# Down weights cast to bf16 in DRAM ahead of the second down part, in a fused attention and FFN layer

### What is the reference?

```python
x = x + layernorm(attn(layernorm(x)))          # q, k, v, softmax, Wo + bo
# the FFN, on z = layernorm(x); HID 4096, INT 8192, LAT 2048
h      = relu(z @ up_w) ** 2
shared = h @ down_w                            # K = 8192
moe    = (z @ fc1_w @ expert_w) * sum(top_k(z @ gate_w, 2))
x = x + layernorm(layernorm_gb(shared + moe @ fc2_w))   # gb: gamma, beta; eps 1e-5
```

### Which lines change?

The weights of the second down part (quads 59 to 66, each of four blocks of 14 x 256 columns) are cast by DRAM-to-DRAM transfers into a new tensor wd_d, as those of the last pass into wl_d already. There are 40 such transfers, one behind the loads of each of quads 0 to 39: the eight of wl first, then 32 of wd_d. From quad 59 on the blocks load from wd_d. hl is loaded after quad 53's first product and no longer after quad 58's fifth; wl[0..4] are loaded ahead of pt(0), without the wait on quad 65's stores; the last pass waits for each wl tile where it first uses it. Some semaphores are merged to make room (onf's into s_cst, gamma's and beta's into gb_ld, f7's and yb's into rb_ld).

```diff
+EARLY = tuple(range(Q_D2, N_QUAD))
+N_CAST = 8 + 4 * len(EARLY)
...
+    wd_d = nc.dram_tensor("wd_d", [len(EARLY), 4, 128, NK * 256], BF16, kind="Internal")
...
+            if q in EARLY:
+                if role == "A11":
+                    g.wait_ge(w_cast, 16 * N_CAST)
+                src = wd_d[EARLY.index(q), 2 * i + j]
             ld, _ = unit_ld(q, role)
             g.dma_start(unit(q, role)[:], src).then_inc(ld, 16)
...
-        def cast_last(k):
-            g.dma_start(wl_d[:, 8 * k:8 * k + 8], WdL[:, 8 * k:8 * k + 8]).then_inc(wl_cast, 16)
+        def cast(k):
+            if k < 8:
+                dst, src = wl_d[:, 8 * k:8 * k + 8], WdL[:, 8 * k:8 * k + 8]
+            else:
+                q, n = EARLY[(k - 8) // 4] - Q_D1, (k - 8) % 4
+                dst = wd_d[(k - 8) // 4, n]
+                src = Wd[q // 8, q % 8, n // 2, n % 2].rearrange("p a b -> p (a b)")
+            g.dma_start(dst, src).then_inc(w_cast, 16)
...
-            if Q_UP + 2 <= q < Q_UP + 10:
-                cast_last(q - Q_UP - 2)
+            if q < 4 * (N_CAST // 4):
+                cast(q)
...
         t.wait_ge(hl_ld, 32)
-        t.wait_ge(wl_ld, 80)
...
                 for k in range(N_HL):
+                    if tc == 0 and (k == 0 or (N_HL * fb + k) % 14 == 0):
+                        t.wait_ge(wl_ld[(N_HL * fb + k) // 14], 16)
...
+        y.wait_ge(u_mm, done(Q_D1 + 2, 1))
+        for th in range(2):
+            y.dma_start(hl[:, th], h_d[th, :, 4 * NK:64]).then_inc(hl_ld, 16)
         y.wait_ge(u_mm, done(Q_D2 - 1, 1))
...
         y.dma_start(dop[1]["B22"][:], h_d[1, :, 3 * NK:4 * NK]).then_inc(d_ld["B22"], 16)
-        for th in range(2):
-            y.dma_start(hl[:, th], h_d[th, :, 4 * NK:64]).then_inc(hl_ld, 16)
...
         z = N_QUAD - 1
-        y.wait_ge(wl_cast, 128)
+        y.wait_ge(w_cast, 16 * N_CAST)
         y.wait_ge(u_mm, done(z, 1))
         load_wl(0)
-        for p in range(4):
-            y.wait_ge(st_st[1][p], 16 * 8)
-        for u in range(2):
-            load_pt(0, u)
...
         y.wait_ge(u_mm, done(z, 7))
         load_wl(4)
+        for p in range(4):
+            y.wait_ge(st_st[1][p], 16 * 8)
+        for u in range(2):
+            load_pt(0, u)
```

More of the change, by code:

```diff
@@ L329, in build_program @@
     d_ld = {r: sem(f"d_ld_{r}") for r in ("B11", "B21", "B12", "B22")}
-    hl_ld, wl_cast, wl_ld, f7_ld = (sem(n) for n in ("hl_ld", "wl_cast", "wl_ld", "f7_ld"))
+    hl_ld, w_cast, rb_ld = (sem(n) for n in ("hl_ld", "w_cast", "rb_ld"))
+    wl_ld = [sem(f"wl_ld{k}") for k in range(5)]
     st_st = [[sem(f"st_st{b}_{p}") for p in range(4)] for b in range(2)]
@@ L333, in build_program @@
     pt_ld = [[sem(f"pt_ld{s}_{u}") for u in range(2)] for s in range(4)]
-    g_ld, b_ld, yb_ld = sem("g_ld"), sem("b_ld"), sem("yb_ld")
+    gb_ld = sem("gb_ld")
     v_sq, v_var, v_sd, z_gam, z_rdy, z_sq, z_var, z_sd, z_c, w_rdy, o_add = (
@@ L338, in build_program @@
     o_st7 = sem("o_st7")
-    s_onf, sq_add, own_sum, own_mm = (sem(n) for n in ("s_onf", "sq_add", "own_sum", "own_mm"))
+    sq_add, own_sum, own_mm = (sem(n) for n in ("sq_add", "own_sum", "own_mm"))
     def tokens(tc):
@@ L509, in pool, with add_rows @@
         add_high(N_QUAD - 2)
-        g.wait_ge(y_st[0], 64)
-        g.wait_ge(y_st[1], 64)
-        for i in range(7):
+        def add_rows(i):
             for u in range(2):
@@ L517, in pool @@
                 g.dma_start(out_d[i, :, f], pt[i % 4][u][:], accum_op=ALU.add).then_inc(o_st[i % 4][u], 16)
+        g.wait_ge(y_st[0], 64)
+        g.wait_ge(y_st[1], 64)
+        for i in range(7):
+            add_rows(i)
     def pe(t):
@@ L594, in pe @@
                     mm.then_inc(qkv_mm, 1)
-        t.wait_ge(s_cst, 48)
+        t.wait_ge(s_cst, 64)
         for dc in range(4, 8):
@@ L600, in pe @@
         r_columns((2, 3), 2)
-        t.wait_ge(s_onf, 16)
+        t.wait_ge(s_cst, 64)
         for j in range(4):
@@ L1177, in result @@
                 else:
-                    v.wait_ge(f7_ld, 64)
+                    v.wait_ge(rb_ld, 64)
                     v.tensor_add(held[:], psp[:, bank], held[:])
@@ L1331, in z_row @@
         def z_row(i):
-            def times_gamma(u):
-                return v.scalar_tensor_tensor(pt[i % 4][u][:], pt[i % 4][u][:], e(i, 2), gam[u][:],
-                                              ALU.subtract, ALU.mult)
             v.wait_ge(vv_ev, 8 * i + 8)
@@ L1347, in z_row @@
             if i == 0:
[L1348 to L1351, removed]
+                v.wait_ge(gb_ld, 64)
+            for u in range(2):
+                v.scalar_tensor_tensor(pt[i % 4][u][:], pt[i % 4][u][:], e(i, 2), gam[u][:],
+                                       ALU.subtract, ALU.mult).then_inc(z_gam, 1)
             v.wait_ge(v_sd, i + 1)
@@ L1355, in z_row @@
             for u, f in pieces(i):
-                v.wait_ge(z_gam, 2 * i + (u + 1 if i < 7 else 1 + u // 2))
+                v.wait_ge(z_gam, 2 * i + 1 + f.start // 2048)
                 b0 = f.start % 2048
@@ L1395, in dve @@
                 v_evict(i, range(7, 8))
-        v.wait_ge(yb_ld, 32)
+        v.wait_ge(rb_ld, 96)
         for u, f in pieces(7):
@@ L1415, in stats @@
             if bi == 0:
-                s.wait_ge(s_cst, 48)
+                s.wait_ge(s_cst, 64)
             s.activation(t_rep[:], t_rep[:], AF.Sqrt, bias=epsc).then_inc(st_sd, 1)
@@ L1664, in sp @@
         y.dma_start(cs[:], cst[:]).then_inc(s_cst, 16)
-        y.dma_start(onf[:], ones_f[:]).then_inc(s_onf, 16)
+        y.dma_start(onf[:], ones_f[:]).then_inc(s_cst, 16)
         y.wait_ge(t_mm, 16)
@@ L1719, in sp @@
             y.wait_ge(st_st[0][p], 16 * st_uses(N_QUAD - 1))
-            y.dma_start(st[0][p][:], pa_d[2 * p:2 * p + 2, :, f7].rearrange("a p f -> p a f")).then_inc(f7_ld, 16)
+            y.dma_start(st[0][p][:], pa_d[2 * p:2 * p + 2, :, f7].rearrange("a p f -> p a f")).then_inc(rb_ld, 16)
         def load_wl(k):
             n = (14, 14, 14, 14, 8)[k]
-            y.dma_start(wl[k][:], wl_d[:, 14 * k:14 * k + n]).then_inc(wl_ld, 16)
+            y.dma_start(wl[k][:], wl_d[:, 14 * k:14 * k + n]).then_inc(wl_ld[k], 16)
         def load_pt(i, u):
@@ L1750, in sp @@
         load_wl(4)
+        for p in range(4):
+            y.wait_ge(st_st[1][p], 16 * 8)
+        for u in range(2):
+            load_pt(0, u)
         y.wait_ge(u_mm, done(z, 3))
         for u in range(2):
-            load_row(gam, gam_d, u, g_ld)
+            load_row(gam, gam_d, u, gb_ld)
         for u in range(2):
@@ L1756, in sp @@
         for u in range(2):
-            load_row(bet, bet_d, u, b_ld)
+            load_row(bet, bet_d, u, gb_ld)
         for i in range(2, 8):
@@ L1764, in sp @@
                 y.wait_ge(y_st[1], 64)
-            y.dma_start(pt[0][u][:], out_d[7, :, 2048 * u:2048 * u + 2048]).then_inc(yb_ld, 16)
+            y.dma_start(pt[0][u][:], out_d[7, :, 2048 * u:2048 * u + 2048]).then_inc(rb_ld, 16)
         for u, f in pieces(7):
             y.wait_ge(o_add, u + 1)
-            y.wait_ge(yb_ld, 32)
+            y.wait_ge(rb_ld, 96)
             y.dma_start(out_d[7, :, f], pt_at(3, f)).then_inc(o_st7, 16)
```

### Where does the old version spend its time?

How to read it: one execution, slowest core, us unless ns; L and a number is a source line. 1 busy time by engine, 2 the same in 40 slices (tenths; PEclk the granted TensorE clock), 3 DMA queues, 4 the chain that set the end, 5 groups by cost and what they waited for, 6 DMA issues and landing times.

```text
span 3086.2 us, 46781 instructions; the slowest of 8 cores (3070.6 to 3086.2 us)
## 1 busy us (share of the span) xinstructions
PE 2932.9 (95%) x18936; PEld 1823.6 (59%) x18936; DVE 1209.4 (39%) x1553; ACT 612.8 (20%) x963; POOL 268.0 (9%) x421
## 2 busy tenths in 40 slices
PE   6899999999999999999999999999999987999785
PEld 2368445864444444444444444588888876888532
DVE  3597100041774233333333334554322324322288
ACT  2223100122760111111111111222111100111066
POOL 1000000000000011100000000000101101101000
PEclk9999999999999999999999999999999998999897
DMA  9784664332585469975555557577788797788979
GB/s 160 118 139 66 99 111 76 60 51 82 181 256 83 82 103 151 156 128 104 103 107 115 117 107 179 101 172 181 138 134 140 127 219 125 126 140 138 272 182 214
DMA packets 96019, 412.24 MB, mean 134 GB/s; under 512 B 9664, under 2 KB 10048, under 8 KB 78656
## 3 DMA queue, kind: packets, MB, share of 16 engines
q0 software_dynamic: 67728, 289.50, 56.8%
q1 hardware_dynamic: 28080, 119.75, 11.9%
HBM read 553.98 MB, written 106.95 MB: 214 GB/s over the span
## 4 chain that ended last, share of the span: by engine, by line
PE 81%; DMA 9%; DVE 5%; issue 2%; DVEq 1%; ACT 1%; POOL 0%; SPq 0%; ACTq 0%; POOLq 0%
PE psp L755 30%; PE psp L766 24%; PE psp L535 10%; PE psp L544 7%; DMA ud<-Wd 5%; PE psp L759 3%; DMA out<-xs 3%; PE psp L669 2%; PE psp L648 2%; PE psp L591 1%; DMA xc<-xb 1%; DVE pt L1328 1%; DVEq L1354 1%; DMA wl<-wl_d 1%; DVE xc L934 1%
## 5 line engine op out<-in xcount | busy, mean ns | idle before, releaser
L755 PE MATMUL psp<-hid,un 128*128 128x512 bf16 x2496 | 553.0, 380 | 0.0
L755 PE MATMUL psp<-h_t,un 128*128 128x512 bf16 x1872 | 416.8, 379 | 2.7 <-ACT tA L1535 2.7
L755 PEld LDWEIGHTS psp<-hid,un 128*128 128x128 bf16 x2496 | 244.5, 98 | 295.4 <-issue 1.9
L766 PE MATMUL psp<-ud,d_B 128*128 128x256 bf16 x3584 | 396.8, 273 | 0.0
L766 PEld LDWEIGHTS psp<-ud,d_B 128*128 128x128 bf16 x3584 | 350.7, 98 | 40.6
L766 PE MATMUL psp<-ud,d_T 128*128 128x256 bf16 x2688 | 305.3, 276 | 40.5 <-DVE d_T L1225 24.6
L755 PEld LDWEIGHTS psp<-h_t,un 128*128 128x128 bf16 x1872 | 183.1, 98 | 223.7 <-issue 3.1
L766 PEld LDWEIGHTS psp<-ud,d_T 128*128 128x128 bf16 x2688 | 265.8, 99 | 75.6 <-issue 41.7
L535 PE MATMUL psp<-xc,w 128*128 128x512 bf16 x896 | 199.9, 385 | 8.1 <-DVE xc L934 8.1
L1552 ACT ACTIVATE tB<-psp 128x512 f32<-128x512 f32 x79 | 47.3, 598 | 708.2 <-PE psp L755 351.1
L1160 DVE TENSOR_TENSOR tA<-psp,tA 128x512 f32<-128x512 f32 x64 | 44.3, 692 | 328.7 <-ACT tA L1566 264.1
(11 more groups left out here) (204 smaller groups left out, 3043.8 us busy)
## 6 DMA issues: line engine op xcount, KB each, us to landing
un<-Wup POOLq DMA_DIRECT2D x128, 512.0 KB, 8.1
ud<-Wd POOLq DMA_DIRECT2D x64, 896.0 KB, 16.3
un<-Wf POOLq DMA_DIRECT2D x60, 512.0 KB, 8.2
pa_d<-st POOLq DMA_DIRECT2D x60, 512.0 KB, 26.2
xc<-xb POOLq DMA_DIRECT2D x16, 1024.0 KB, 50.4
xs<-xn SPq DMA_DIRECT2D x8, 2048.0 KB, 10.8
out<-xs SPq DMA_DIRECT2D x8, 2048.0 KB, 15.4
h_d<-hst SPq DMA_DIRECT2D x64, 256.0 KB, 9.1
```

The lines of the kernel that those rows point to most:

```text
L755: mm = t.matmul(psp[:, bank], w[:, 128 * c:128 * c + 128], x[:, c], start=(fresh and c == 0), stop=(c == 15), skip_group_check=True)
L766: mm = t.matmul(psp[:, bank, 256 * jj:256 * jj + 256], x[:, c, tok:tok + 128], w[:, 256 * c:256 * c + 256], start=(fresh and c == 0 and jj ...
```

### What were the times without the change?

| | before |
|---|---|
| profiled execution | 3087.69 us |
| span of the slowest core, page | 3086.2 us (cores: 3070.6 to 3086.2) |
| TensorE busy | 2932.9 us, 95% |
| second down part and last pass | about 2540 to 3086 us |
| TensorE, 2330 to 2670 us | busy 309.33 of 340.00 us, granted clock 0.95, DMA share 0.84 |
| TensorE, 2780 to 2950 us | busy 149.77 of 170.00 us, granted clock 0.93, DMA share 0.89 |
| ud<-Wd, 2300 to 3086 us | 48 loads, 896.0 KB each, median 20.7 us to landing |
| gam<-gam_d, bet<-bet_d | median 14.8 and 23.4 us to landing |
| the last pass | starts at 2919.19 us; its first 64 matmuls take 16.11 us; first row's gamma step at 2937.99 us |

### What was expected?

TensorE was taken to run products back to back and stop only for operands. Gains of 20, 13, 6 and some 7 us, together 46, less 2 for casts, gave 44 us: 3045 us, 8 times in 10 between 3034 and 3060.

### Did it help?

The kernel now needs 1.1% less time.

The kernel took 3052.8, 3053.3 and 3056.2 us against 3085.5 to 3090.7 us before: ratio 0.9892, 95% interval 0.9878 to 0.9906, so 1.1% or some 33 us (29 to 38) faster. All times here are of executions in which no half of the chip ran at a lower clock than the other.

The account below looks back on a forecast made before the run.

Parts of the forecast that it names:

- The stop at the change of parts: Before the second down part: of TensorE's 24.6 us wait for d_T, 20 us expected back.
- The waits on combined weights: Down parts: of 15.9 us in four TensorE waits, 13 us expected back, about one wait lying in the first part.
- The wait before the last pass: Before the last pass: of 11.4 us waiting for its weights, 6 back, as bet's broadcast needs 23.4 us to land.
- The clock: TensorE's granted clock, 0.95 over 2330 to 2670 us, fell after the stops; some 7 us expected back.
- The casts: First 40 quads: 32 more casts taken as hidden, 0 to 6 us lost in the first quads, 2 us booked.
- The strongest way to the other side: Casts delay loads by 2 us in 32 more quads: 64 us against 46, 3107 us; slower by over 0.2%: 0.03.

### Why was the prediction mostly right?

**The main cause.** The kernel stopped where the software queue, which carries the weight blocks and the down parts' stores, was behind. At the change of parts it got four fp32 blocks and four accumulating stores within 8 us, and the last block needed 49.03 us to land; VectorE, which works in order, could then make the second part's transformed activations (d_T) only late, and TensorE stood still for 24.6 us. With blocks that are bf16 in DRAM the last one needed 31.34 us and the stop was 6.9 us. With these weights alone, and the loads in their old order, the kernel took 3060.2 and 3060.5 us, some 26 of the 33 us gained; with the order alone it took 3077.1 to 3082.5 us. With only the first and the last quad's weights of the part cast it took 3056.0 to 3060.4 us, against 3052.8 to 3056.2 with all eight, a difference that the intervals don't resolve: what counted was the queue at two moments, not its load over eight quads. Over 2560 to 2860 us the queue's packets took 81.2% of the DMA engines' time before and 56.3% after, for the same 39.5 MB as the profile counts them. Whether that comes from the halved reading or from the dropped conversion, no run here separates.

**The stop at the change of parts.** 20 of 24.6 us were forecast to come back, and 17.7 did. Both parts of the change were needed: 16.2 us of it were left with the new order of loads alone, 13.1 with the cast weights alone. At this place the order means that hl, the last pass's h, is loaded earlier. hl goes over SyncE's queue and the blocks over the software queue, yet taking hl away shortened the stop by 6 us with the cast weights (13.1 to 6.9) and by 8 us without them (24.6 to 16.2). The Trainium skill, DMA: Bandwidth & Descriptors, section Issuing engines are not separate DMA queues, says that transfers of all issuing engines end up on the same 16 DMA engines and interleave; these two runs agree.

**The waits on combined weights.** Before, TensorE waited 15.9 us, in four waits, for weight combinations that VectorE makes. 13 us of it were forecast to come back, 6.5 came. This step failed: it put about one of the four waits in the first down part, where the weights stay fp32, without splitting the row by stretch. Three lie there. The row of before, split, has 0.9 us in one wait over 2160 to 2330, 6.1 in two over 2330 to 2500 and 8.9 in one in the last quad. The 8.9 are gone. The other three were not within the change's reach, and the slowest core after had 9.4 us of such waits in the first part.

**The wait before the last pass.** Of the 11.4 us for the last pass's weights (wl) 6 were forecast to come back and 5.4 to be lost again to a wait for bet, the broadcast of beta. The 11.4 went, VectorE waited 4.7 us for bet in the first row, and the last pass grew by 1.7 us: 9.7 us net. The mechanism was right and oversized, as bet landed in 17.3 us and no longer in 23.4. With the new order and the weights still fp32, bet landed in 23.4 us, VectorE waited 13.2 us for it and 6.1 us for the first reloaded rows (pt(0)), and the last pass grew by 11.4 us, more than forecast. With bet issued ahead of the second rows (pt(1)) in that kernel, the wait for it fell to 6.2 us; the whole time did not change beyond its interval.

**The clock.** 7 us were forecast to come back from a higher granted clock. 37.0 us less in the down parts is 35.6 us fewer waits and 1.4 us of all else, so no more than about that much was the clock. The granted clock of 0.95 over 2330 to 2670 us was taken for a loss on busy time, but its dip lies mostly in the stops themselves. Before, from 2545 to 2565 us, in the 24.6 us stop, it was 0.50 (1.2 GHz) while TensorE ran 2 matmuls; from 2565 to 2570 it was 0.65, and from 2570 on 1.00 (2.4 GHz). What it costs is read from the matmuls: over 2540 to 2580 us 125 of them took 15.42 us, against 109.0 ns each at 1.00 (180.00 us for 1651), a loss of 1.8 us. After the change the 6.9 us stop cost nearly as much: 33.11 us for 289 over the same stretch, a loss of 1.6 us. The 6.4 us stop at the end of the first part cost 1.5 us (40.00 us for 353 over 2500 to 2540), and before, the 8.9 us stop cost 1.9 us in the 27 matmuls up to 2880 us. By these four stops, of 6.4 to 24.6 us, a shorter stop gives back hardly any clock. The 8.9 us stop went altogether, which fits the 1.4 us.

**The casts.** A loss of 2 us was forecast. 0.9 us lie between the starts of the first down quad (quad 51) on the two slowest cores, less than the spread over such cores (2167.3 to 2171.8 us before), and with all casts made but none used the kernel took 3080.0 and 3081.7 us, against 3077.1 to 3082.5 without the 32 new ones. The strongest way to the other side was that each cast delays the next quad's loads by 2 us, 64 us in all; that did not happen under the up quads. It is real elsewhere: eight more casts under the expert and fc2 quads made quad 51 start 24 to 28 us later, and the kernel took 3069.5 to 3071.0 us, 0.9928 of the kernel before, though its down parts were the shortest of all slowest cores, 697.8 us.

The terms that came, 17.7 + 6.5 + 11.4 + 1.4 - 1.7 - 0.9, are the 34.4 us between the two profiled spans, 9.6 less than the 44 forecast. The forecast was 6.5 us too high for the combined weights, 5.6 for the clock and 2.3 for the change of parts; it was 3.7 too low before the last pass and 1.1 too low for the casts. So 4.8 of the 14.4 us that were forecast too much were made good by luck, by misses to the other side.

### What carries over to other kernels?

Where a queue that casts is behind only at a few moments, cast those blocks ahead and leave the rest: two quads of eight gave nearly all of it here. Put the casts where TensorE is bound and the DMA engines have room, and look at each stretch for itself: 32 such transfers were free under the up quads, with DMA then busy 0.78 to 0.85, and eight under the expert and fc2 quads cost 24 us or more at 0.86. Before a wait is booked as gain, split its row by stretch, price the clock by the time per matmul rather than by its mean over a stretch, and look for the next load that the stage will then reach too early.

### What was unexpected of the hardware?

In every execution one core of each pair (0 and 1, 2 and 3, and so on) ended 3 to 20 us after the other, and which one it was changed: before, in the profiled execution, cores 1, 3, 5 and 7, after 0, 2, 5 and 6. In both profiled executions the later one starts quad 51 later and also waits more in the down parts. The changed kernel's profiled execution, cores 0 and 1, first and last matmul of ud:

```profile
L783 PE MATMUL psp<-ud,d_B x3584: 272/273/273, 2168.9 to 2883.0; 128*128 128x256 bf16 x200
```

```profile
L783 PE MATMUL psp<-ud,d_B x3584: 272/273/273, 2165.1 to 2870.9; 128*128 128x256 bf16 x200
```

3.8 us at the start have become 12.1 at the end. The Trainium skill, HBM Reference, section Specifications (TRN2), says that the two cores of a pair share the bandwidth of one memory domain; that would fit, but no run here shows that it is the cause. It matters for what one compares: between the two profiled executions core 3 gained 48 us and core 6 only 21, as each was the later of its pair in one of them alone. The metric takes the later core of a pair both times.
